# Three tanh chunks instead of two in an RK4 loop: chunk 0's products first, part of output 2 last

**Profile.** How to read it: one execution, slowest core, us unless ns; L and a number is a source line. 1 busy time by engine, 2 the same in 40 slices (tenths; PEclk the granted TensorE clock), 3 DMA queues, 4 the chain that set the end, 5 groups by cost and what they waited for, 6 DMA issues and landing times.

```text
span 5473.1 us, 576379 instructions
## 1 busy us (share of the span) xinstructions
PE 4355.4 (80%) x263627; PEld 3675.5 (67%) x263627; DVE 4921.8 (90%) x28491; ACT 2036.0 (37%) x9479; POOL 5.7 (0%) x16
## 2 busy tenths in 40 slices
PE   8987777777777777777777777777777777777777
PEld 3446666666666666666666666666666666666666
DVE  6779999999999999999999999999999999999998
ACT  4433333333333333333333333333333333333333
POOL 0000000000000000000000000000000000000000
PEclk9999999999999999999999999999999999999999
DMA  5100000000000000000000000000000000000000
GB/s 228 49 17 0 0 8 0 8 0 8 0 0 8 0 8 0 8 0 0 8 0 8 0 8 0 0 8 0 8 0 8 0 0 8 0 8 0 8 0 8
DMA packets 11599, 57.09 MB, mean 10 GB/s; under 512 B 2616, under 2 KB 2616, under 8 KB 8512
## 3 DMA queue, kind: packets, MB, share of 16 engines
q1 hardware_dynamic: 11056, 55.84, 2.6%
q10 hardware_dynamic: 528, 1.05, 0.1%
HBM read 40.11 MB, written 16.78 MB: 10 GB/s over the span
## 4 chain that ended last, share of the span: by engine, by line
DVE 43%; PE 42%; issue 13%; ACT 1%; DVEq 0%; DMA 0%; SPq 0%; ACTq 0%
PE ps L645 37%; DVE xb L690 18%; DVE tanh_parts L690 6%; DVE xb L851 6%; DVE xb L871 2%; DVE drive L690 2%; DVE xb L888 2%; DVE xb L970 2%; DVE xb L959 2%; PE ps L533 2%; DVE xb L966 1%; ACT xb L452 1%; PE ps L551 1%; PE ps L587 1%; PE ps L576 1%
## 5 line engine op out<-in xcount | busy, mean ns | idle before, releaser
L645 PE MATMUL ps<-coup,tanh_parts 128*8 128x96 f16 (+1 forms) x262272 | 4024.0, 219 | 1076.5 <-DVE tanh_parts L690 1068.1
L645 PEld LDWEIGHTS ps<-coup,tanh_parts 128*8 128x8 f16 x262272 | 3514.7, 87 | 1586.5 <-DVE tanh_parts L690 1499.4
L690 DVE SCALAR_TENSOR_TENSOR xb<-xb 128x64 f32<-128x64 f32 (+2 forms) x14851 | 2558.1, 209 | 35.1
L452 ACT ACTIVATE xb<-xb 128x24 f32<-128x24 f32 (+1 forms) x4098 | 940.2, 229 | 2945.6 <-DVE xb L690 2935.0
L851 DVE STREAM_TRANSPOSE xb<-ps 128x96 f32<-128x96 f32 (+1 forms) x4096 | 1291.9, 315 | 298.3 <-PE ps L645 264.2
L690 DVE SCALAR_TENSOR_TENSOR tanh_parts<-xb,first_now 128x24 f16<-128x24 f32 (+1 forms) x4098 | 702.0, 171 | 53.9
L497 ACT ACTIVATE xb<-xb 128x64 f32<-128x64 f32 x2048 | 499.1, 244 | 64.3
L871 DVE SCALAR_TENSOR_TENSOR xb<-xb 128x64 f32<-128x64 f32 x2049 | 454.1, 222 | 40.9 <-issue 40.9
L465 ACT ACTIVATE tanh_parts<-xb 128x24 f16<-128x24 f32 (+1 forms) x1024 | 178.4, 221 | 16.1
L458 ACT ACTIVATE xb<-xb 128x64 f32<-128x64 f32 x512 | 131.3, 256 | 131.5 <-DVE xb L690 131.5
L959 DVE TENSOR_SCALAR xb<-xb 128x64 f32<-128x64 f32 x512 | 158.1, 309 | 0.0
(11 more groups left out here) (69 smaller groups left out, 677.7 us busy)
## 6 DMA issues: line engine op xcount, KB each, us to landing
xb<-in_x SPq DMA_DIRECT2D x8, 2048.0 KB, 7.8
drive<-in_x_pt SPq DMA_DIRECT2D x8, 2048.0 KB, 24.3
out_pt<-drive SPq DMA_DIRECT2D x16, 1024.0 KB, 4.7
drive<-in_coupling_t SPq DMA_DIRECT2D x8, 512.0 KB, 11.2
mask_v<-in_cond SPq DMA_DIRECT2D x8, 132.0 KB
probs<-in_wo ACTq DMA_DIRECT2D x1, 1024.0 KB, 5.4
w_qkv<-in_wq SPq DMA_DIRECT2D x1, 64.0 KB, 3.8
w_qkv<-in_wk SPq DMA_DIRECT2D x1, 64.0 KB, 5.2
```

The source lines that it names most:

```text
L452: nc.scalar.activation(cols(tanh_sb, CHUNKS[j]), cols(q, CHUNKS[j]), ACT.Tanh, scale=unit_of[1.0])\
L645: last = nc.tensor.matmul(product(s, j)[SQ * g:SQ * g + B * (parts.stop - parts.start), :], tanh_parts[:, k, B * parts.start:B * parts.sto ...
L690: return V.scalar_tensor_tensor(out=out, in0=a, scalar=factor, in1=c, op0=ALU.mult, op1=op1)
```

**Starting point.**

| | us |
|---|---|
| median of 3 runs (5475.42 to 5476.76) | 5475.62 |
| the profiled execution | 5474.95 |
| its span, first to last instruction | 5473.1 |
| first loop transpose to last, in the span | 377.5 to 5466.5 |
| one step of the loop, four stages | 9.94 |

**Task.**

```python
def _derivative(q, p, drive, coupling, bias):
    i_couple = jnp.tanh(q) @ coupling.T
    dq = q - q ** 3 / 3.0 - p + drive + i_couple + bias
    dp = EPSILON * (q + ALPHA - BETA * p)
    return (dq, dp)

def _rk4_step(q, p, drive, coupling, bias):
    dq1, dp1 = _derivative(q, p, drive, coupling, bias)
    dq2, dp2 = _derivative(q + 0.5 * DT * dq1, p + 0.5 * DT * dp1, drive, coupling, bias)
    dq3, dp3 = _derivative(q + 0.5 * DT * dq2, p + 0.5 * DT * dp2, drive, coupling, bias)
    dq4, dp4 = _derivative(q + DT * dq3, p + DT * dp3, drive, coupling, bias)
    q_next = q + DT / 6.0 * (dq1 + 2 * dq2 + 2 * dq3 + dq4)
    p_next = p + DT / 6.0 * (dp1 + 2 * dp2 + 2 * dp3 + dp4)
    ...
x = x + _L0_cond_ref(x, cond_2048, ...)
x = x + _L1_cond_ref(cond_2048, cond_2048, x, L1_cond_coupling, L1_cond_bias)
```

**Patch.** Chunks become three, of 2, 3 and 3 blocks. PE's order becomes a table of eight entries, each a range of input blocks and an output chunk. `tanh_parts` gets two buffers, one for even and one for odd stages. The forecast's share of the weights is written by one ScalarE instruction instead of two, with a semaphore of its own (`first_ready`). On VectorE each stage has one transpose, one `q_of` and one `rest_of` more, and the side work stands in new places; of the side semaphores `z_ready` goes, `z_rest_ready`, `p_all_ready` and `p_raw_ready` come. The arithmetic is the same. Rests and PSUM outputs use `stage % 2` buffers; there were two PSUM sets before too (now 6 banks instead of 4).

```diff
-CHUNKS = [(0, 3), (3, 8)]
+CHUNKS = [(0, 2), (2, 5), (5, 8)]
-ORDER = [(0, 0), (0, 1), (1, 0), (1, 1)]
+ORDER = [((0, 2), 0), ((0, 2), 1), ((0, 2), 2),
+         ((2, 5), 0), ((2, 4), 1),
+         ((5, 8), 0), ((4, 8), 1), ((2, 8), 2)]
...
-        tanh_parts = sb("tanh_parts", [P, NC, ROWS], F16)
+        tanh_parts = sb("tanh_parts", [P, 2, NC, ROWS], F16)
...
                 act.wait_ge(hat_ready, forecasts)
-                for j in range(NCH):
-                    nc.scalar.activation(tanh_part(j, FIRST), by_block(tanh_hat, CHUNKS[j]), ACT.Copy,
-                                         scale=TANH_SCALE).then_inc(parts_ready[j], 1)
+                nc.scalar.activation(first_part((0, NC)), all_blocks(tanh_hat), ACT.Copy,
+                                     scale=TANH_SCALE).then_inc(first_ready, STAGES)
...
                     if s == FORECAST_PASS:
-                        counted = pe.snap(counted + 1)
+                        pe.wait_ge(first_ready, counted)
+                    for place, (ks, j) in enumerate(ORDER):
+                        if seen < NCH and ks[1] > CHUNKS[seen][0]:
+                            pe.wait_ge(parts_ready[seen], counted)
+                            seen += 1
...
+                if s == 1:
+                    turn_product(1, 0, now)
+                    trace((now - 2) * (COLS // STAGES))
+                    q_of(1, 0, now)
+                    turn_product(1, 1, now)
+                    y_less_g0()
+                    q_of(1, 1, now)
+                    rest_of(2, 0, made)
+                    turn_product(1, 2, now)
+                    p_sum_r1()
+                    q_of(1, 2, now)
+                    rest_of(2, 1, made)
+                    z_of_third(now)
+                    p_sum_q2(made)
+                    rest_of(2, 2, made)
+                if s == 2:
+                    turn_product(2, 0, now)
+                    q_of(2, 0, now)
+                    turn_product(2, 1, now)
+                    look_ahead((now + (STAGES + 1)) * (COLS // STAGES))
+                    q_of(2, 1, now)
+                    rest_of(3, 0, made)
+                    turn_product(2, 2, now)
+                    z_without_last(now)
+                    q_of(2, 2, now)
+                    rest_of(3, 1, made)
+                    z_of_fourth(now)
+                    p_sum_q3(made)
+                    rest_of(3, 2, made)
...
             def after_rest(s, now, made):
                 if s == 2:
+                    p_next(now)
                     cubic_of(3, made)
+                    clip_p(now)
                     base_of(3, made)
                 if s == 3:
+                    z_of_clipped(now)
+                    cubic_of(0, made)
                     g0_of()
                     base_of(0, made)
```

More of the change, by code:

```diff
@@ L270, in build @@
         forecast_ready = sem("forecast_ready")
+        first_ready = sem("first_ready")
         hat_ready = sem("hat_ready")
@@ L509, in _ @@
                     if following == FORECAST_PASS:
-                        first_part_for_rest(act.snap(made + step))
+                        first_part_for_rest(made)
                     now = made
@@ L636, in _, with products @@
                 output(B - 1, t)
-            def products(s, kj, j, begins, ends, parts):
+            def products(s, weights, ks, j, begins, ends, parts):
                 n0, n1 = CHUNKS[j]
-                for k in range(*CHUNKS[kj]):
+                for k in range(*ks):
                     for half in range(2):
@@ L651, in products, with blocks_left @@
+                                stop=ends and k == ks[1] - 1 and half == 1,
                                 tile_position=(0, SQ * g), skip_group_check=True)
                 return last
-            pe.wait_ge(start_ready, NCH + 2)
-            for kj, j in ORDER:
-                last = products(1, kj, j, kj == 0, kj == NCH - 1, slice(FIRST, FIRST + 1))
+            def blocks_left(place, j):
+                return sum(ks[1] - ks[0] for ks, to in ORDER[place:] if to == j)
+            pe.wait_ge(start_ready, 3)
@@ L658, in _ @@
+            for place, (ks, j) in enumerate(ORDER):
+                last = products(1, FORECAST_PASS % 2, ks, j, blocks_left(place, j) == NC,
+                                blocks_left(place + 1, j) == 0, slice(FIRST, FIRST + 1))
             last.then_inc(start_done, 1)
-            with pe.Fori(1, 1 + (STAGES + 1) * STEPS, STAGES + 1) as counted:
+            with pe.Fori(1, 1 + STAGES * STEPS, STAGES) as counted:
                 for s in range(STAGES):
-                    seen = [False] * NCH
-                    left = [NCH] * NCH
+                    seen = 0
@@ L1000, in until_rest @@
                 made = after(now)
-                turn_product(s, 0, now)
                 if s == 0:
+                    turn_product(0, 0, now)
                     y_of()
+                    q_of(0, 0, now)
+                    turn_product(0, 1, now)
+                    z_of_second()
+                    q_of(0, 1, now)
+                    rest_of(1, 0, made)
+                    turn_product(0, 2, now)
+                    q_sum_g0()
+                    q_of(0, 2, now)
+                    rest_of(1, 1, made)
@@ L1004, in until_rest @@
+                    p_sum_g0()
+                    forecast_next(made)
+                    rest_of(1, 2, made)
                 if s == 1:
+                    turn_product(1, 0, now)
                     trace((now - 2) * (COLS // STAGES))
[L1006 to L1014 removed]
@@ L1067, in stage @@
                 made = until_rest(s, now)
-                after_rest(s, made)
+                after_rest(s, now, made)
                 return made
```

126 lines of the change are left out of this document (53 added, 73 removed).

**Forecast.** VectorE and PE were taken to bound the kernel in turns; the four stages (2.22, 2.37, 2.32, 2.54) sum to 9.45 us a step against 9.94, 251 us less over 512 steps: forecast 5225 us, range 5160 to 5430.

**Outcome.** Faster: a run takes 2.3% less time than it did.

The changed kernel takes 5347.24 us (median of 4 runs, 5346.76 to 5348.44), the kernel before, run beside it, 5475.52. The ratio is 0.9766 (95% interval 0.9749 to 0.9783): 128 us faster, where 251 were forecast. The sign and the range hold the result; half of the gain is missing, and most of what follows is about that half. The profiled execution took 5347.43 us, its span 5345.6.

The account below looks back on a forecast made before the run.

Parts of the forecast that it names:

- What bounds the kernel, and the mechanism: Each stage: VectorE and PE take turns; early outputs and chunk 0's rest ahead of the last transpose save 0.49 us a step.
- Prices: Per-instruction times, all stages: 64-column group of four matmuls 0.029 us, 64-column transpose 246 ns, 16-column `q_of` 0.17 us.
- The signs of 0.41 and 0.64 for PE's idle: Expected in the timeline: PE idles near 0.41 us before chunk 0 in three stages, 0.64 before stage 0.
- That leaves 0.09 us a stage in hand: VectorE's side work behind the first rest ends 1.43 us after it, the next transpose can start at 1.52: 0.09 spare.
- The new semaphore waits of the side sums ... priced at nothing: VectorE's side sums: waits for results several instructions old cost nothing; one that holds in each stage would cost 61 us.
- Transpose 1 waits for PE at 1.54 + 0.09: Stage 2: VectorE's transpose of output 1 waits for PE, 1.54 us after PE's start plus 0.09 of chunk waits; stage 2.32.
- `first_ready` is set two stages before PE asks for it: PE's wait for the forecast's share of the weights: the semaphore is set two stages early; no cost was put on it.
- Under a microsecond, once: Before the loop: all unchanged but for some first products, costing under a microsecond, once.
- VectorE as the bound: Rival: VectorE's added instructions find no cover, adding 1.12 us a step, 6048 us, slower; chance 0.04.
- Narrow matmuls: Rival on PE: a 64-column group takes 0.042 us, as if it had 96 columns; 5547 us, slower; chance 0.06.
- chunk 2: Rival: PE starts early, then waits for the last rest; with side work delaying it 0.23 us, 5475, the same; chance 0.04.
- code reloaded in the loop: Rival: PE's longer loop code no longer stays loaded, at least 3.8 us a step, 7171 us, slower; chance 0.02.

**Why the prediction was half right.**

- **What bounds the kernel, and the mechanism: right.** The round runs through transpose, `q_of` and rest, and the rest ahead of the last transpose shortens it: with the rest behind, the gain is gone (5497.97). It takes the early outputs as well: in PE's plain order it is gone, too (5876.57).
- **Prices: right.** 64-column transposes (245 ns), 16-column steps (163 ns), narrow matmuls on the line. The chain of stage 0 from transpose 0 to PE's start was 0.28 + 0.10 + 0.31 + 0.10 + 0.22 = 1.01, and is 2009.51 - 2008.50 = 1.01. Stage 3, 2.54, is 2.53. Stage 1, 2.37, is 2.37 once its successor starts without the double wait. The signs of 0.41 and 0.64 for PE's idle were counted from 1.81 us of groups; the profile's rows run some 0.19 longer, to the end of the last matmul, so that its 0.45 before stage 0 is the 0.64.
- **"That leaves 0.09 us a stage in hand": the step that failed.** It was worked out in one stage for all, and from side work alone. VectorE's branch, once in two steps, was not in it, though the trace of before shows its idle (254 times, 40.9 us in all). It takes 0.35 us more than a plain start; some 0.12 of cover hide part, 0.24 a pass show, 60 us. The text had the price ready (each 0.1 us a stage uncovered costs 205 us) but not the event.
- **The same step, from stage 3 into stage 0: failed.** The 0.09 was worked out behind stage 0's own first rest, and there it holds: without the branch `base_of` lets the next instruction start at 2010.30 + 0.41 = 2010.71, 1.43 after the rest at 2009.28, and the transpose comes at 2010.81, 1.53 after it. Behind stage 3's rest other side work stands, and nothing was worked out. There VectorE is through after 1.45 (2007.05 to 2008.50), while PE, which starts 0.03 sooner after a shorter rest and has no chunk waits, would have been done after 0.19 + 1.23 = 1.42. The stage is 0.05 longer, 26 us: 0.03 for VectorE, 0.02 for PE's 1.23 in place of 1.21. "A transpose 0 that starts right behind `base_of`" was named as a sign of a wrong forecast, and stands at 2008.50.
- **"The new semaphore waits of the side sums ... priced at nothing": failed for `clip_q`.** Not its wait, but counting its semaphore up by four makes it start 0.07 late; 14 us. This is part of the 26 above.
- **"Transpose 1 waits for PE at 1.54 + 0.09" in stage 2: failed.** VectorE gets there later than PE, since transpose 0 and its `q_of` stand ahead (0.28 + 0.10), so at 1.21 + 0.09 + 0.38 = 1.68 and not 1.63. Stages 1 and 2 together are 0.05 longer than summed, 26 us.
- **"`first_ready` is set two stages before PE asks for it": true, and yet not free.** PE's start with two waits is 0.09 later. But it costs 3.5 us and not 0.09 x 512 = 46, since the chunk waits of that stage go in return.
- **"Under a microsecond, once": failed.** The loop is entered 2.4 us later, 1.9 of it before the first products start (374.28 for 372.41), and the first pass through the loop's code, for which the sum has no term, costs 12.7. PE's waits for its own issue and its clock at the 1.2 GHz level are read from the trace; the prediction kept the granted clock at 1.00, which held in the loop alone. That instruction loads pace it is not shown: there are only 18 in place of 15, and no run took it apart.
- **Rivals.** VectorE as the bound did not come for the whole step, but in two places, stage 0 and behind the branch. Narrow matmuls, chunk 2 and code reloaded in the loop did not happen: 18 instruction loads in all. The estimate from the Trainium skill, VectorE: DVE Perf Modes, of 0.73 us a step for twelve more instructions would have meant 5849 us; its 58 cycles stand in that page's errata section, not among the rules.

**What to carry to other kernels.**

Work out the cover of an engine in every stage by itself, with the waits that this very stage has, and put the loop's own instructions into the list: a branch that hides under a wait today shows in full on the day the wait goes. An early start gained at one place is often given back at the next wait, so take a delay's price from the round, not from the delay. Longer loop bodies pay only until an engine's code no longer stays loaded. Read the granted clock in the first pass and after long waits too, not only in the steady loop.

**What the hardware showed unexpectedly.**

- The end of a loop's pass leaves VectorE 0.31 us without work in the changed kernel and moves the next instruction by 0.35; in the kernel before 0.16 (40.9 us in 254 times). Whether that is the branch instruction alone, no run shows. The Trainium skill, Advanced Engine Details and Errata, Control Flow Timing, gives about 0.108 us for a compare-and-branch; by that alone it would have stayed inside the 0.12 of cover and cost nothing. The measurement decides: 37 us for half of the branches.
- A `tensor_scalar` that waits and raises its semaphore by four started 0.19 us after its predecessor, by one 0.12.
- PE's start behind a rest took 0.05 to 0.06 us with one wait and 0.14 with two.
- In the first pass over the changed loop, with waits for issue of 1.25 to 2.1 us between PE's runs of matmuls, the granted clock read 0.50, the 1.2 GHz level, from 382 to 405 us; in the kernel before it read 1.00 there.
- A VectorE loop of eight steps is loaded anew in each pass, 57 KB and 2.8 us of VectorE's idle; one of four steps is not (9 loads on that queue in all). In 40 of 61 passes TensorE's granted clock fell after that wait, and they took 1.0 us longer.
